# A graph layer and a mixture layer: eight bias transfers ahead of a list write, and the last tiles of the dense stage turned in another order

### Which function is being tuned?

```python
def reference(x, src, dst, w1, b1, w2, b2, Wr, br, W1, eb1, W2, eb2, gamma, beta):
    mlp = lambda h: relu(h @ w1 + b1) @ w2 + b2
    xn = layernorm(x)
    agg = segment_sum(mlp(xn[dst]), src, 6250)       # 100000 edges
    x = x + mlp(xn + agg)
    xf = layernorm(x)                                # one batch of 6250 tokens
    p = softmax(capped(softmax(mean(xf) @ Wr + br)))
    top_w, top_i = softmax_of_top_2(p)               # two experts for all tokens
    y = sum(w * (gelu(xf @ W1[i] + eb1[i]) @ W2[i] + eb2[i]) for w, i in zip(top_w, top_i))
    return x + layer_norm(y + xf, gamma, beta)
```

### What does the change do?

Three things are moved, and nothing is added or left out.

1. On POOL, eight bias transfers stand ahead of the wait for the class runs instead of five, and none stands between the write of `run_list` and the read of `run_first`.
2. On ACT, the copy of a round's sum (L1038 before) stands ahead of the copies of turned tiles and of the quad's relus in the same slot.
3. At the end of the dense stage (`LAST_SUM` is slot 133) the 0/1 matrices of the last gather are made ahead of the normalisation of tiles 24 to 27; tiles 24 and 25 are turned in slot 133 behind the last sum, not in 131; tiles 26 and 27 in 136, not in 132; tile 47 is normalised in 136 (before: 132) and turned in 138 (before: 134).

```diff
+        LAST_SUM = PRE + 2 * (GROUPS * ROUNDS - 1)
...
+        def root_slot(s):
+            t, tiles = items[s]
+            return LAST_SUM + 3 if tiles[0] == TILES - 2 else t + ROOT_AFTER
+        def turn_slot(s):
+            t, tiles = items[s]
+            if tiles[0] == TILES - 2:
+                return LAST_SUM + 5
+            at = t + TURN_AFTER
+            if at == LAST_SUM - 1:
+                return LAST_SUM + 3
+            return LAST_SUM if at == LAST_SUM - 2 else at
...
-            for q in range(5):
+            for q in range(8):
                 add_b2(q)
             e.wait_ge(s_run_at, 2)
             e.dma_start(run_list...)
-            add_b2(5)
             e.wait_ge(s_run_list, 16)
             e.indirect_dma_start(run_first...)
-            for q in range(6, STEPS):
+            for q in range(8, STEPS):
                 add_b2(q)
...
+                for r in round_due(k, 0):
+                    ...
+                    e.activation(U[r % 2][:, :], bank[0][:, 0:D], ACT.Copy, scale=keep[:, 0:1]).then_inc(s_uh, 1)
-                for s, tiles in due(k, TURN_AFTER):
+                for s, tiles in turns_due(k):
...
-                if slot(k)[0] == "gather":
+                if slot(k)[0] == "gather" and k < LAST_SUM:
                     one_hots(*slot(k)[1:])
...
                 prepare(k + 2)
+                if k + 3 == LAST_SUM:
+                    one_hots(*slot(k + 3)[1:])
```

More of the change, by code:

```diff
@@ L571, in due, with turns_due @@
             return [(s, tiles) for s, (t, tiles) in enumerate(items) if t == k - after]
+        def root_slot(s):
[9 more added lines that the diff above has]
+            return LAST_SUM if at == LAST_SUM - 2 else at
+        def turns_due(k):
+            return [(s, tiles) for s, (_, tiles) in enumerate(items) if turn_slot(s) == k]
         def roots_due(k):
             out = []
-            for s, tiles in due(k, ROOT_AFTER):
+            for s, tiles in ((s, tiles) for s, (_, tiles) in enumerate(items) if root_slot(s) == k):
                 if tiles[0] >= FIRST:
@@ L1015, in _ @@
                 copy_blocks([c + 2 for c in chunks_of(k) if c + 2 < CHUNKS])
-                for s, tiles in due(k, TURN_AFTER):
+                for r in round_due(k, 0):
+                    if r == 0:
+                        e.wait_ge(s_keep, 1)
+                    e.wait_ge(s_agg, GROUPS * (r + 1))
+                    since(e, s_tu, max(r - 1, 0))
+                    e.activation(U[r % 2][:, :], bank[0][:, 0:D], ACT.Copy, scale=keep[:, 0:1]).then_inc(s_uh, 1)
+                for s, tiles in turns_due(k):
                     e.wait_ge(s_tx, s + 1)
@@ L1032, in _ @@
                         e.activation(h, h, ACT.Relu).then_inc(s_hd, 1)
-                for r in round_due(k, 0):
-                    if r == 0:
-                        e.wait_ge(s_keep, 1)
-                    e.wait_ge(s_agg, GROUPS * (r + 1))
-                    since(e, s_tu, max(r - 1, 0))
-                    e.activation(U[r % 2][:, :], bank[0][:, 0:D], ACT.Copy, scale=keep[:, 0:1]).then_inc(s_uh, 1)
             e.wait_ge(s_dif, 1)
```

### What does the profiler show before the change?

The page is one execution under the profiler, slowest core; times in us unless marked ns, Lnnn a source line. Parts: engine busy times, 40 slices in busy tenths (PEclk is TensorE's granted clock), DMA queues, the critical chain, the costliest instruction groups (busy, mean ns, idle before and its releaser), DMA issues.

```text
span 1016.6 us, 15925 instructions
## 1 busy us (share of the span) xinstructions
PE 925.1 (91%) x5067; PEld 549.2 (54%) x5067; DVE 784.3 (77%) x2245; ACT 569.3 (56%) x1143; POOL 609.9 (60%) x635
## 2 busy tenths in 40 slices
PE   5899994869999999899999999999489999999996
PEld 2455552334555555555555555555256666766675
DVE  7889993986776776866876876865668788889995
ACT  6899962435355354455454455454278677566661
POOL 2102114767777777777777777777005667666774
PEclk8899897999999999999999999999769999999999
DMA  9853899333433443434334434333120000000001
GB/s 302 118 100 99 143 143 306 109 84 97 139 102 105 112 122 101 113 104 133 102 98 115 121 98 125 105 98 105 27 94 6 22 22 22 33 32 21 22 22 63
DMA packets 61740, 98.66 MB, mean 97 GB/s; under 512 B 9014, under 2 KB 47399, under 8 KB 61655
## 3 DMA queue, kind: packets, MB, share of 16 engines
q0 software_dynamic: 26640, 61.37, 25.1%
q1 hardware_dynamic: 34426, 35.31, 10.9%
q10 hardware_dynamic: 588, 0.93, 0.3%
HBM read 77.79 MB, written 19.78 MB: 96 GB/s over the span
## 4 chain that ended last, share of the span: by engine, by line
PE 66%; DVE 14%; ACT 8%; issue 4%; DMA 4%; POOL 3%; SPq 0%; DVEq 0%; ACTq 0%; POOLq 0%
PE bank L1325 23%; PE bank L1473 12%; PE bank L1459 11%; PE bank L1315 6%; PE bank L1306 6%; PE bank L1345 3%; DMA zb_table<-G 2%; POOL G L799 2%; PE bank L1200 2%; DVE G L1908 1%; PE bank L1215 1%; ACT XT L950 1%; PE bank L1355 1%; DVE G L1906 1%; ACT G L992 1%
## 5 line engine op out<-in xcount | busy, mean ns | idle before, releaser
L865 POOL DMA_INDIRECT G<-table,edge_row x355 | 354.6, 999 | 113.9 <-issue 107.2
L1325 PE MATMUL bank<-G,MHL 128*128 128x512 f16 x1372 | 353.0, 380 | 0.2 <-DVE XT L1937 0.2
L1010 ACT ACTIVATE G<-bank 128x512 f16<-128x512 f32 x343 | 203.8, 597 | 215.5 <-PE bank L1315 214.6
L1325 PEld LDWEIGHTS bank<-G,MHL 128*128 128x128 f16 x1372 | 132.6, 97 | 96.0 <-issue 1.6
L1315 PE MATMUL bank<-G 128*128 128x256 f16 x686 | 135.1, 278 | 12.7 <-DVE G L1908 12.5
L1908 DVE TENSOR_TENSOR G<-iota_two,in_cell 128x512 f16<-128x512 f16 x343 | 144.1, 420 | 0.0
L1906 DVE TENSOR_TENSOR G<-iota_two,in_cell 128x256 f16<-128x256 f16 x343 | 99.6, 290 | 43.9 <-PE bank L1315 19.0
L1473 PE MATMUL bank<-MHL 128*128 128x256 f16 (+1 forms) x1176 | 130.6, 273 | 0.4 <-DVE G L2179 0.3
L1473 PEld LDWEIGHTS bank<-MHL 128*128 128x128 f16 (+1 forms) x1176 | 115.2, 98 | 16.6 <-DVE MHL L2023 0.7
L1315 PEld LDWEIGHTS bank<-G 128*128 128x128 f16 x686 | 66.1, 98 | 95.6 <-DVE G L1908 20.2
L1459 PE MATMUL bank<-G,MHL 128*128 128x512 f16 x528 | 115.9, 379 | 1.9 <-ACT G L1082 1.9
(11 more groups left out here) (345 smaller groups left out, 1234.1 us busy)
## 6 DMA issues: line engine op xcount, KB each, us to landing
X<-in_L_gnn_b POOLq DMA_DIRECT2D x12, 512.0 KB, 12.9
zb_table<-G SPq DMA_DIRECT2D x12, 512.0 KB, 4.7
table<-MHL SPq DMA_DIRECT2D x12, 512.0 KB, 6.2
XT<-zb_table SPq DMA_DIRECT2D x12, 512.0 KB, 3.9
G<-table,edge_row POOLq DMA_INDIRECT x355
out<-G SPq DMA_DIRECT2D x11, 512.0 KB, 2.9
X<-in_x SPq DMA_DIRECT2D x2, 1536.0 KB, 14.8
X<-in_x SPq DMA_DIRECT2D x2, 1024.0 KB, 10.6
```

What stands on the lines that cost most here:

```text
L865: e.indirect_dma_start(rows[g % RING][:, j, :], None, table, bass.IndirectOffsetOnAxis(ap=edge_row[:, at:at + 1], axis=0),).then_inc(s_row ...
L1010: e.activation(blocks[c % ARING].rearrange("p a b -> p (a b)")[:, 0:n], bank[3 + c % 2][:, 0:n], ACT.Copy).then_inc(s_ev, 1)
L1325: ins = e.matmul(bank[1 + m][:, :], MHL[:, t, h * D + m * P:h * D + (m + 1) * P], blocks[c % ARING].rearrange("p a b -> p (a b)"), start=( ...
```

### What were the times without the change?

| | |
|---|---|
| three timed runs | 1018.24, 1019.18 (median), 1019.61 us |
| the profiled execution | 1018.42 us, of which 1016.6 us are the span |
| PE, DVE, ACT, POOL busy | 91%, 77%, 56%, 60% of the span |
| mean granted TensorE clock | 0.964 of full speed |
| chain that ended last, by engine | PE 66%, DVE 14%, ACT 8%, issue 4%, DMA 4%, POOL 3% |

### What happened to the run time?

The kernel now needs 0.83% less time.

The changed kernel took 1010.96 us (median of four, 1009.55 to 1011.74), the kernel before, beside it, 1019.39 us (median of four, 1018.24 to 1021.18): a ratio of 0.9917, 95% interval 0.9901 to 0.9933, or 8.4 us less. The forecast was 1010.1. The profiled execution took 1009.55 us. Single executions of a kernel differ here by some us, and why is part of what follows.

What follows compares the result with a forecast made beforehand. It took PE for most of the span, held up by late stores from a DMA backlog on both queues from about 96 us. Terms 5.9 + 0 + 2.8 = 8.7 us off the time before gave 1010.1 us, range 1008 to 1012.

Steps and rivals of the forecast that it cites:

- The bias transfers: Opening stage: three transfers issued earlier use an idle DMA stretch, so stores land in time and PE's gaps close; 5.9 us.
- The signs named: Trace at 100 to 150 us: stores under 12 us, no ACT wait for zb_table, no PE gap; POOL's window 5 us earlier.
- both ends, 5.1 and 6.8: Opening-stage gain: PE's two gaps of 5.07 us closed, plus up to 1.72 us if its clock need not fall.
- The late list: Opening stage: run_list's write queues behind transfer 7, leaving at about 98.1 us; costed at nothing, with 16 us of cover.
- ACT's order: Slots 31 and 37: a round's sum copied ahead of other ACT work; taken as 0, between -0.4 and +0.4 us.
- The end: End of dense stage: last sums come earlier, so sum_rows moves from 723.87 to 721.07; 2.8 us, ends 0 and 3.2.
- it just fits: End of dense stage: tile 47's normalisation of 2.2 us is covered by 2.6 us, from add_turned's end to second2's end.
- what is won ahead of it is kept: After 180.71 us POOL's windows and DVE's merges set the pace up to the dense stage, so earlier gains are kept.
- POOL didn't take over: Rival in the opening stage: POOL's last window and key_list become the bound, only 3 us won there; 1013 us, chance 0.09.
- The backlog went: Rival in the opening stage: the backlog stays, stores are late again, only 2.8 us are left; 1016 us, chance 0.07.
- The end gave back: Rival at the dense stage's end: tile 47's normalisation or the turning doesn't fit its cover; 1013 us, chance 0.06.
- The slower case: Rival: class-run transfers take 22.8 us each in q0, the list is late and DVE's sort stands; 1035 us, chance 0.03.

Runs made afterwards that it cites:

- the three others with three transfers behind the list: The kernel before with only ACT's new order (0.9999), only the new dense-stage end (0.9963), or bias transfers 5 to 7 behind the read of run_first (0.9998).
- POOL's part alone: The kernel before with only POOL's new order, eight bias transfers ahead of the list and none between its write and read: 1013.27 us, ratio 0.9915.
- the end alone: The kernel before with only the new end of the dense stage, ACT's copy of a round's sum ahead only in slot 133: ratio 0.9963.
- the changed one without ACT's part: The changed kernel with ACT's old order except in slot 133, the last with sums: 1010.15 us, ratio 0.9888.
- the one with both gaps and windows mended: The changed kernel with some tiles turned or normalised a slot later and the third quad's four window reads ahead of the first gather: 1004.13 us, 0.982.
- one bias transfer behind the list: The kernel before with seven bias transfers ahead of the list, one behind it, none between its write and read: 1014.68 us, ratio 0.9895.

### Why was the prediction right, and where it wasn't?

**The bias transfers: the mechanism was right, the size too small.** The signs named all came: stores at 3.0 us (under 12 named), no wait of ACT, no gap of PE between steps 9 and 11, the window 7.7 us earlier, 6.7 counted from the list (5 named). Taking the transfers away has the same effect as moving them. Forecast 5.9 us; the first pair of profiles shows 6.3 from list to first gather. For the execution that was read the sum holds on PE: both gaps closed, 5.07 us; four products in 1.03 and not 1.84, and eight in 1.16 and not 2.02, 1.67 us; less the new wait of 0.81 us for DVE's low half, which the text had named: 5.93. The step that was mis-sized is the one that took both ends, 5.1 and 6.8, from the gaps of a single execution. That one was mild: 131.4 us, while the three others with three transfers behind the list took 134.4, 136.2 and 137.1, with ACT's longest wait at 7.7 to 8.3 us and not 6.60. The new order takes 125.1 to 126.2. Timed with POOL's part alone the term is 8.7 us (7.2 to 10.2), over the upper end. Why the backlog weighs more in some runs is not settled.

**The late list** was rightly costed at nothing: `run_first` was read 4.07 us after the list was issued, and DVE, which didn't wait for it, used it at 113.76 us, ahead of the 114.81 of the earlier trace rows. DVE's timeline:

```profile
113.76 0.24 DVE L1715 SCALAR_TENSOR_TENSOR G<-G,row_no 126x31 f32<-126x31 f32 x1
```

By the rule on order in one queue, from the Trainium skill's page "DMA: Bandwidth & Descriptors" (section "Two DMAs through the same engine are not ordered"), the list could wait behind the transfers; the trace agrees: the list was there at 97.53 us, 9.7 us after transfer 7 had been issued at 87.80, and a bias transfer takes 9.5. One such transfer is what it waits for, not three; the text put the end of that transfer at 98.1.

**ACT's order** at 0 was right: 0.9999, with an interval (1.6 us less to 1.3 us more) that is wider than the -0.4 to +0.4 of the text.

**The end: 2.8 was too much, for two reasons that hide each other.** The first pair gives 3.9 us. But in the execution that I read, PE's clock had already fallen at the last sums (five in 1.89 us); the others with the old end need 17.4 to 17.6 us to `msum` and not 19.5. In POOL's part alone the clock was up there. Its `sum_rows`, `add_turned` and `second2`, in DVE's and PE's timelines:

```profile
719.73 0.48 DVE L1922 SCALAR_TENSOR_TENSOR w1s<-bank,keep,w1s 128x256 f32<-128x256 f32 x1
720.76 0.42 DVE L1929 TENSOR_TENSOR XT<-XT,bank 128x256 f32<-128x256 f32 x1 [0.55 <-PE bank L1333]
721.68 1.13 PE L1344 MATMUL bank<-w2s,XT 128*128 128x256 f32 x4 [0.96 <-ACT XT L1026]
```

Against this kernel `sum_rows` comes 7.41 us after the last `add_turned` but one instead of 9.80, 2.4 earlier, and 0.6 is given back. The step that failed is "it just fits". Its cover of 2.6 us was read with `second2` at 2.07 us; with the clock up it runs from 720.76 + 0.42 = 721.18 to 721.68 + 1.13 = 722.81, 1.6 us, and the normalisation of tile 47 takes 2.2: 0.6 too long. In the changed kernel, too, it ends last: at 720.27 + 0.41 = 720.68, `second2` at 719.13 + 1.49 = 720.62. The text allowed for a faster `second2`, but counted it as 0.4 won against the slow one. 17.4 - 15.6 = 1.8 us remain (1.3 to 2.1 over the seven executions with the new end), beside 3.8 (2.0 to 5.5) in the timed runs of the end alone; what makes up that difference is open.

**What the text didn't see** is the dense stage. It held that what is won ahead of it is kept. It was kept in every trace up to the first gather, and then 2.7 to 3.8 us went to a lower clock behind PE's gaps, in all executions profiled but three: the kernel before, the changed one without ACT's part, and the one with both gaps and windows mended. That the prediction compared with one of these three, and still hit the total, is luck: larger terms at both ends of the first pair and 2.4 us from stretches that nothing touched made up for it. That the gain came out at 8.4 us where 8.7 was forecast is luck as well: beside a kernel before that took 1024.36 us the same change gained 13.1, and the intervals of the two ratios (0.9901 to 0.9933, 0.9844 to 0.9886) don't meet. Why the kernel before differs from group to group, by more than the changed one, is open; the traces of the kernels with its order on POOL differ from the list to the first gather (131.4 to 137.1 us) and, with the clock, in the dense stage (487.5 to 491.3). Why the clock falls behind a gap of 3.63 us in one execution and not in another is not settled; the runs show only that none of the change's parts decides it and that with the gaps gone it didn't fall there.

**The rivals.** POOL didn't take over: its first window behind the branch still waits for DVE's merge (5.59 us). The backlog went, rather than stay. The end gave back 0.6 of 2.4. The slower case would have needed a list late by 29 us.

### What carries over to other kernels?

A burst of transfers costs little while both queues have room and a great deal once the stores behind it are later than their buffers allow (here between 16.8 and 20.2 us): move it into a stretch where the DMA engines stand idle, and ask of one transfer more what it does to the next round, since the price isn't linear. Before closing an engine's gaps, add up busy and issue time of the engine beside it; if that sum fills the stretch, close both or neither. A size read from one execution carries that execution's clock, so look at the granted clock of the very stretch, in two executions, before a term is put down.

### What did the runs show of the hardware?

The granted clock of the same 20 us, around the same gap of 3.63 us of PE at the same instruction, was 1.00 in two of the twelve profiled executions that have this gap and 0.83 in the other ten. An indirect transfer on POOL held its engine for 1.00 us on average and the next came 0.30 us later, so that 77% busy was all there was. With two queues loaded, stores of 512 KB went from 3.0 to over 20 us; with one bias transfer behind the list they took 16.8 us at almost no cost.
